# A transformer layer's attention outputs kept turned until a reworked last stage, and an opening that makes q, k, v of group 0 while weights are quantised

**Profile.** How to read it: one execution, slowest core, us unless ns; L and a number is a source line. 1 busy time by engine, 2 the same in 40 slices (tenths; PEclk the granted TensorE clock), 3 DMA queues, 4 the chain that set the end, 5 groups by cost and what they waited for, 6 DMA issues and landing times. The chain is left out here.

```text
span 2661.6 us, 55085 instructions
## 1 busy us (share of the span) xinstructions
PE 2495.5 (94%) x14690; PEld 1210.8 (45%) x14690; DVE 2259.2 (85%) x4939; ACT 1629.7 (61%) x3325; POOL 73.4 (3%) x263
## 2 busy tenths in 40 slices
PE   3699999999998799999999999999999999999979
PEld 1355555655555144344344344444444443433337
DVE  6889889889998798898888889888888988988803
ACT  2355445454553077777777777777777777767752
POOL 0000000000000100000000000000000000000000
PEclk9799999999999599999999999999999999999999
DMA  5021112112211502111112112012011111110017
GB/s 183 32 71 57 65 67 71 58 60 71 71 50 67 140 26 64 28 53 59 36 47 65 30 53 65 23 59 63 26 59 44 44 59 30 51 53 6 7 41 216
DMA packets 168616, 157.81 MB, mean 59 GB/s; under 512 B 47216, under 2 KB 147312, under 8 KB 168432
## 3 DMA queue, kind: packets, MB, share of 16 engines
q1 hardware_dynamic: 168288, 155.10, 19.2%
q10 hardware_dynamic: 144, 0.26, 0.0%
HBM read 95.81 MB, written 58.72 MB: 58 GB/s over the span
## 5 line engine op out<-in xcount | busy, mean ns | idle before, releaser
L1089 ACT ACTIVATE prob<-score 128x512 f32<-128x512 f32 (+3 forms) x2560 | 1158.6, 542 | 472.0 <-PE score L1018 252.1
L1161 DVE TENSOR_REDUCE top<-tile 128x1 f32<-128x512 f32 x1536 | 956.5, 682 | 98.8 <-PE tile L988 92.0
L1013 PE MATMUL score<-qs,ks 99*128 99x512 bf16 (+3 forms) x2560 | 810.9, 351 | 7.1 <-ACT prob L1089 3.1
L988 PE MATMUL tile<-ks,qs 96*128 96x512 bf16 (+3 forms) x2560 | 785.9, 356 | 22.7 <-DMA ks<-qkp 14.8
L1033 PE MATMUL acc<-prob,vs 128*32 128x512 f32 (+3 forms) x5120 | 537.9, 535 | 0.0
L1166 DVE CUSTOM_DVE_ANT_0 tile<-tile,mask 128x128 f32<-128x128 f32 (+3 forms) x1024 | 471.3, 520 | 57.1 <-PE tile L988 41.1
L1013 PEld LDWEIGHTS score<-qs,ks 99*128 99x128 bf16 x2560 | 246.3, 97 | 395.8 <-ACT prob L1089 209.1
L988 PEld LDWEIGHTS tile<-ks,qs 96*128 96x128 bf16 x2560 | 236.3, 98 | 318.4 <-DVE top L1161 101.5
L362 PE MATMUL gu<-wguT,xT 128*128 128x512 f32 (+1 forms) x768 | 315.0, 563 | 20.1 <-DVE hid L670 20.1
L1033 PEld LDWEIGHTS acc<-prob,vs 128*32 128x32 f32 x5120 | 130.3, 109 | 242.9 <-issue 139.3
L362 PEld LDWEIGHTS gu<-wguT,xT 128*128 128x128 f32 x768 | 145.2, 193 | 167.7 <-issue 125.2
(11 more groups left out here) (101 smaller groups left out, 1739.3 us busy)
## 6 DMA issues: line engine op xcount, KB each, us to landing
qkp<-parts SPq DMA_DIRECT2D x192, 128.0 KB
vscr<-vt SPq DMA_DIRECT2D x16, 1024.0 KB, 4.5
vs<-vscr SPq DMA_DIRECT2D x16, 1024.0 KB, 5.7
qs<-qkp SPq DMA_DIRECT2D x64, 192.0 KB, 3.4
ks<-qkp SPq DMA_DIRECT2D x64, 192.0 KB, 3.4
x_all<-in_x SPq DMA_DIRECT2D x16, 512.0 KB, 8.9
qs<-qkp SPq DMA_DIRECT2D x64, 128.0 KB, 3.1
ks<-qkp SPq DMA_DIRECT2D x64, 128.0 KB, 3.1
```

What stands on the lines that cost most here:

```text
L988: mm = nc.tensor.matmul(bank[:, h * width:(h + 1) * width], qs[par][0:ROWS, h0 + h, q0:q0 + P], ks[par][0:ROWS, h0 + h, k0:k0 + width], st ...
L1013: mm = nc.tensor.matmul(bank[:, 0:width], ks[par][0:ROWS_M, h, kb * P:(kb + 1) * P], qs[par][0:ROWS_M, h, qb * GROUP + off:(qb + 1) * GROU ...
L1089: nc.scalar.activation(prob[:, k % PROB_SLOTS, 0:width], score[:, k % SCORE_SLOTS, 0:width], ACT.Exp, scale=HEAD ** -0.5).then_inc(probs_r ...
L1161: nc.vector.tensor_reduce(top[:, j, h0, c:c + 1], bank, AX.X, ALU.max).then_inc(tile_taken, 1)
```

**Starting point.**

| | before |
|---|---|
| time, median of 3 runs | 2662.52 us (2662.07 to 2663.43) |
| time of the profiled execution | 2663.43 us |
| its span | 2661.6 us |
| busy PE / DVE / ACT over the span | 2495.5 / 2259.2 / 1629.7 us |
| busy PE / DVE / ACT from 950 to 2400 us (attention) | 1436.45 / 1293.91 / 1064.33 us of 1450 |
| first product of group 0's hidden rows on VectorE | starts at 98.6 us |
| normalising of the last attention output | starts at 2573.83 us |

**Task.**

```python
def fp4_quant_dequant(x):                      # blocks of 16 along the last dim
    scale = jnp.maximum(jnp.max(jnp.abs(xb), axis=-1, keepdims=True) / 6.0, 1e-12)
    idx = jnp.searchsorted(_MID, jnp.abs(xb / scale))
    return _GRID[idx] * jnp.sign(xb / scale) * scale

xn = layernorm(x)
q, k, v = heads(xn @ Wq.T), heads(xn @ Wk.T), heads(xn @ Wv.T)
scores = where(causal, rope(q) @ rope(k).T / sqrt(16), min)
attn = (softmax(scores) @ v).merge_heads() @ Wo.T
ffn = fp4_linear(silu(fp4_linear(xn, w_gate)) * fp4_linear(xn, w_up), w_down)
out = x + attn + ffn
```

**Modification.** Opening: the weights and the identity that q, k, v need are loaded on ScalarE's queue; TensorE makes the turned x and q, k, v of group 0 before the turned gate weights; the weights are rounded in the shorter form that the activations use, with the magnitude on ScalarE; the down weights are turned at the end of this lead; the statistics of the other groups are taken in two parts around the rounding of the down weights.

Attention: the accumulated bank is copied to SBUF and stored as it is, still turned and undivided, sums among its rows; the transposes and the normalising go. ORDER is a new string with as many letters of each kind. In the last round the sums of batches 0 to 2 and six of sixteen groups of outputs are loaded into buffers that are free by then; the reciprocals are split into three bfloat16 parts on GpSimd and go through DRAM to another layout.

Last stage: a matmul with a 0/1 matrix spreads the reciprocals over the rows of each head, VectorE scales the turned outputs with them, and a product with Wo follows directly. Its loads are issued at the start, ten groups of outputs on ScalarE's queue. The diff is cut: blank lines and, in the opening and the last stage, most of the removed lines are left out.

```diff
...
+        def down_blocks(i):
+            return (i, i + 1) if i < 4 else (i,)
+        flat = [a.rearrange("p a b -> p (a b)") for a in (silu[:], turned[:], nscale[:], wdT[:])]
+        gate_rows = [wgu_raw[:, rows, :].rearrange("p r k -> p (r k)") for rows in GU_ROWS]
+        hT_flat = hT[:].rearrange("p a b c -> p (a b c)")
+        weights = [(gate_rows[0], flat[0], hT_flat, flat[2]), (gate_rows[1], flat[1], flat[3], scale[:]),
+                   (wd_raw[:].rearrange("p k i -> p (k i)"), flat[0], hT_flat, flat[2])]
...
+            pe.wait_ge(qkv_loaded, 2 * 16)
+            for kind, t, ahead in lead[:BEFORE_XQ]:
                 job(None, None, kind, t, ahead)
+            pe.wait_ge(w_quantised, 2)
+            for k in range(KT):
+                turn_gate(k)
+            for kind, t, ahead in lead[BEFORE_XQ:]:
+                job(None, None, kind, t, ahead)
+            pe.wait_ge(w_taken, KT)
+            pe.wait_ge(pads_set, 2)
             wait_taken(pe, None, None, ("xq", 0, 0))
...
+            def weight_magnitude(n):
+                piece, room, magic_room, _ = weights[n]
+                w = piece.shape[1]
+                act.wait_ge(w_scaled, n + 1)
+                nc.scalar.activation(magic_room[:, 0:w], room[:, 0:w], ACT.Abs, scale=MAGIC).then_inc(w_magic, 1)
+            def take_gate(k):
+                act.wait_ge(w_turned, k + 1)
+                nc.scalar.copy(wguT[:, k, :], gu[:, k, 0:GU]).then_inc(w_taken, 1)
...
+            act.wait_ge(vt_set, 1)
+            lead_taken(("x", 0), ("x", 1))
+            weight_magnitude(0)
+            lead_taken(("qk", 0), ("qk", 1))
+            weight_magnitude(1)
+            lead_taken(("qk", 2), ("qk", 3), ("v", 0))
+            magnitude(0, 0, HALF * DIM)
+            take_gate(0)
+            magnitude(1, 1, HALF * DIM)
+            take_gate(1)
+            lead_taken(("xq", 0), ("xq", 1))
+            weight_magnitude(2)
+            lead_taken(("wd", 0), ("wd", 2), ("wd", 4), ("wd", 5))
...
+            def scale_w(n):
+                piece, room, _, scales = weights[n]
                 w = piece.shape[1]
                 b = w // FP4_BLOCK
+                fp4_scaled(nc, link, piece, amax[:, 0:b], scales[:, 0:b], inv[:, 0:b], room[:, 0:w]).then_inc(w_scaled, 1)
+            def round_w(n):
+                piece, room, magic_room, scales = weights[n]
+                w = piece.shape[1]
+                dve.wait_ge(w_magic, n + 1)
+                fp4_rounded(nc, link, room[:, 0:w], magic_room[:, 0:w], scales[:, 0:w // FP4_BLOCK], piece
+                            ).then_inc(w_quantised, 1)
+                dve.wait_ge(w_quantised, n + 1)
+            def statistics(tiles):
                 for t in tiles:
                     last = nc.vector.bn_stats(stats[:, t, :], x_all[:, t, :])
                 link(last)
...
+            dve.wait_ge(x_first, 16)
+            statistics(range(0, GT))
+            variances(range(0, GT))
+            reciprocals(range(0, GT), 1)
+            for n in range(2):
+                dve.wait_ge(gu_loaded[n], 16)
+                scale_w(n)
+                dve.wait_ge(w_scaled, n + 1)
+            for n in range(2):
+                round_w(n)
+            nc.vector.memset(wdT[64:P, IT - 1, :], 0.0).then_inc(pads_set, 1)
             scale_x(0, 0, 0)
             scale_x(0, 1, 1)
             round_x(0, 0)
             round_x(1, 1)
+            dve.wait_ge(w_loaded, 16)
+            dve.wait_ge(xq_ready, 2)
+            scale_w(2)
+            dve.wait_ge(x_loaded, (GROUPS - 1) * 16)
+            statistics(range(GT, 3 * GT))
+            round_w(2)
+            statistics(range(3 * GT, TILES))
+            variances(range(GT, TILES))
             rope_products(0, None)
-            dve.wait_ge(x_loaded, (GROUPS - 1) * 16)
-            variances(range(GT, TILES))
             reciprocals(range(GT, TILES), 2)
...
+def load_sums(sp, d, dst, b, loaded):
+    for qb in range(QB):
+        src = d["oscr"][:, b * QB + qb].rearrange("h (k r) c -> h k r c", r=VW)[:, :, HEAD, :]
+        sp.dma_start(dst[qb * HEADS:(qb + 1) * HEADS, :], src).then_inc(loaded, 16)
+def batch_recips(d, p, batches):
+    return d["rscr"][p, batches].rearrange("b g h c -> (g h) b c")
+def turned_groups(flat):
+    return [flat[:, n:n + KT * GROUP].rearrange("p (k c) -> p k c", c=GROUP) for n in range(0, flat.shape[1], KT * GROUP)]
+def load_turned(eng, d, dst, g, k, loaded):
+    for h in range(HGS // KT):
+        src = d["oscr"][k * HGS // KT + h, g].rearrange("(k r) c -> k r c", r=VW)[:, 0:HEAD, :]
+        rows = slice(h * HG * HEAD, (h + 1) * HG * HEAD)
+        eng.dma_start(dst[rows, k, :], src).then_inc(loaded, 16)
+def load_recips(eng, d, recips, b, loaded):
+    for p in range(PARTS):
+        eng.dma_start(recips[p * HEADS:(p + 1) * HEADS], d["rscr"][p, b].rearrange("q h c -> h q c")
+                      ).then_inc(loaded, 16)
+def split_recips(pool, nc, links, base, rest, parts):
+    nc.gpsimd.tensor_copy(parts[0], rest).then_inc(links, 1)
+    pool.wait_ge(links, base + 1)
+    nc.gpsimd.tensor_tensor(rest, rest, parts[0], ALU.subtract).then_inc(links, 1)
+    pool.wait_ge(links, base + 2)
+    nc.gpsimd.tensor_copy(parts[1], rest).then_inc(links, 1)
+    pool.wait_ge(links, base + 3)
+    return nc.gpsimd.tensor_tensor(parts[2], rest, parts[1], ALU.subtract)
...
+                        if more is False and e[1] == 1:
+                            for stored in out_stored:
+                                await_on(sp, sp_passed, stored, it * (QB // 2 * 16) + 1)
+                            await_on(sp, sp_passed, scores_ready, it * HEAD_STEPS)
+                            for b in range(BATCH - 1):
+                                load_sums(sp, d, sums[:, b, :], b, sums_loaded)
+                            for g, dst in enumerate(ahead):
+                                for k in range(KT):
+                                    load_turned(sp, d, dst, g, k, ahead_loaded)
...
+            await_on(sp, sp_passed, pick_ready, 1)
+            await_on(sp, sp_passed, recips_split, 1)
+            for p in range(PARTS):
+                sp.dma_start(batch_recips(d, p, slice(0, BATCH - 1)), sum_parts[:, p, :, :]).then_inc(recips_stored, 16)
+            await_on(sp, sp_passed, recips_stored, PARTS * 16)
+            for b in range(BATCH - 2):
+                load_recips(sp, d, recips[:, b * QB:(b + 1) * QB, :], b, recips_loaded)
+            await_on(sp, sp_passed, ahead_loaded, len(ahead) * HGS * 16)
+            await_on(sp, sp_passed, recips_loaded, (BATCH - 2) * PARTS * 16)
...
-            def out_turn(it, more, e):
-                pe.wait_ge(acc_taken, it * QB + e[1] + 2)
-                bank = tile_slot(it, more, e)
-                for t in range(GT):
-                    mm = nc.tensor.transpose(bank[:, t * P:(t + 1) * P], acc_sb[:, t * P:(t + 1) * P], identf[:])
-                mm.then_inc(tile_full, 1)
...
             def take_acc(it, e):
                 act.wait_ge(pv_done, it * STEPS + e[1] + 1 + PROB_STEPS)
-                nc.scalar.copy(acc_sb[:], acc[:]).then_inc(acc_taken, 1)
+                qb = e[2]
+                act.wait_ge(out_stored[qb % 2], it * (QB // 2 * 16) + qb // 2 * 16 + 1)
+                nc.scalar.copy(acc_sb[:, qb % 2, :], acc[:]).then_inc(acc_taken, 1)
...
-            def normalise(it, more, e):
-                qb = e[1]
-                dve.wait_ge(tile_taken, place(it, more, e)[0] + TILE_SLOTS)
-                sums = tile_bank(it, more, e).rearrange("p (t e) -> p t e", e=VW)
-                link(nc.vector.reciprocal(recip[:], sums[:, :, HEAD]))
-                dve.wait_ge(out_stored[qb % 2], it * (QB // 2 * 16) + qb // 2 * 16 + 1)
-                nc.vector.tensor_tensor(ot[:, qb % 2], sums[:, :, 0:HEAD],
-                                        recip[:].unsqueeze(2).broadcast_to([P, GT * HG, HEAD]),
-                                        ALU.mult).then_inc(tile_taken, 1)
...
+            dve.wait_ge(sums_loaded, (BATCH - 1) * QB * 16)
+            nc.vector.reciprocal(sums, sums).then_inc(recips_ready, 1)
...
+            load_sums(sp, d, sums[:], BATCH - 1, sums_loaded)
+            load_recips(sp, d, last_recips[:, 0:QB, :], BATCH - 2, recips_loaded[0])
+            for g in range(GROUPS):
+                if g == 2:
+                    sp.wait_ge(recips_split, 1)
+                    for p in range(PARTS):
+                        sp.dma_start(batch_recips(d, p, slice(BATCH - 1, BATCH)).rearrange("p b c -> p (b c)"),
+                                     sum_parts[:, p, :]).then_inc(recips_stored, 16)
+                if g == 4:
+                    sp.wait_ge(recips_stored, PARTS * 16)
+                    load_recips(sp, d, last_recips[:, QB:2 * QB, :], BATCH - 1, recips_loaded[1])
+                sp.wait_ge(prod_taken, (g + 1) * GT)
+                sp.dma_start(rows[g], y[g % Y_SLOTS][:]).then_inc(y_stored[g % Y_SLOTS], 16)
+            for stored in y_stored:
```

(96 more changed lines are left out.)

236 lines of the change are left out of this document (81 added, 155 removed).

**Predicted.** The prediction took TensorE as the limit in attention and VectorE in the opening, with the last stage almost all TensorE. Attention 40, opening 21 and last stage 13 made 74 us off 2662.5, so 2589 us, range 2565 to 2614.

**After the run.** The kernel now needs 1.0% less time.

The changed kernel takes 2635.03 us (2633.98 to 2636.0, four runs) against 2662.3 us; the ratio is 0.9898, 95% interval 0.9885 to 0.991. The profiled execution took 2636.0 us, its span is 2634.1 us. So 27 us came off, where 74 were forecast.

The account below looks back on a forecast made before the run.

Parts of the forecast that it names:

- Opening, 21 us forecast: Opening: closed waits for magnitudes and shorter rounding of weights give back 21 us; the statistics stay.
- VectorE's waits for ScalarE of 14.2 and 1.9 us: Opening: VectorE's waits for ScalarE's magnitudes should close once projections are made during quantisation.
- about 5 had been assumed without a row: Opening: the shorter rounding drops about 5 us more.
- Attention, 40 us forecast: Attention: taking the transposes off TensorE, the limit, saves about 40 us over 64 outputs.
- 64 outputs give back about 40 us: Attention: with TensorE the limit, removing four transposes from each of 64 outputs saves about 40 us.
- 0.6 to 0.73 us each: Attention: TensorE time per output for the transposes, the upper figure with the wait for the copy feeding them.
- if the new interleaving is as tight as the old one: Attention: condition on the 40 us; otherwise TensorE waits 5 to 6 us more per round, ending at about 2715 us.
- Last stage, 13 us forecast as a gain: Last stage: transposes and first load's wait go, spreading products and scalings come in; net 13 us saved.
- the two engines share about 3.5 us for each group: Last stage: TensorE and VectorE together need about 3.5 us a group, some 56 us for sixteen.
- The sum behind the 13: Last stage: 87 us from the last output before, some 56 us for sixteen groups, about 7 and 3 us given back.
- The round trip of the first reciprocals: Ahead of the last stage: first batches' reciprocals, stored and read back behind the last output, cost about 7 us.
- the last reciprocal: Last stage: the last reciprocal costs another 3 us of the gain.

**Why the prediction was wrong.**

The direction was right; 74 us were forecast and 27 came. Of the 47 us that are missing, 17 are a wait in the last attention round, about 8 a gain per round that was over-sized, and 22 the last stage, which lost 9 us instead of giving 13. The main cause is the new loads of attention outputs, for which the prediction had no price in either stage. In the last attention round those of six groups, together with the sums (the prefetch), are issued ahead of a small transfer that TensorE needs, and TensorE waits 17.0 us; in the last stage those of the other ten groups arrive too late. Named with four heads as their slowest dimension they end in 4 small packets each, which by that count means 4 of the 16 DMA engines; named with sixteen rows there they end in 16, and the forty loads of the last stage hold their queue 0.62 us each in the median instead of 1.78. With the loads named in that order and the prefetch moved behind the small transfer, and nothing else changed but the matching order of two constants, the kernel took 2607.8 us instead of 2635.0: 16.8 us less in attention and 10.0 in the last stage.

**Opening, 21 us forecast: right.** The first hidden rows of group 0 start 21.1 us earlier, and the kernel before with the new opening alone took 2641.5 us, 20.7 us less. VectorE's waits for ScalarE of 14.2 and 1.9 us closed as foreseen, and quantising the weights took VectorE 27.7 us instead of 33.6, 5.9 less, where about 5 had been assumed without a row.

**Attention, 40 us forecast, 15.5 us measured from first to last copy.** The step that failed is "64 outputs give back about 40 us", and in two ways.
- Its size. The transposes and the wait beside them were put at 0.6 to 0.73 us each; a round of four outputs got 1.98 us shorter (102.68 to 100.70 us), 0.5 us an output, about 32 us in all. That TensorE is the limit was read from its busy share, 1436 us of 1450. That share cannot carry it: in 300 us of attention TensorE shows 297.9 us busy before, 296.2 in the changed kernel, and 296.1 with the transposes gone but the old order of steps kept, where little was gained. Added work decides it. Under the new order of steps, the new string ORDER, TensorE is the limit: twelve extra products a round cost 2.58 us, all of their work, while 2.7 us of extra work on VectorE cost 0.28. The condition "if the new interleaving is as tight as the old one" carried more than it seemed to. With the old string the same removal brought only 0.48 us a round, and the new string with the transposes kept cost 0.40 us more than the old. Neither half of the change earns the gain; the two together do. What holds the rounds up under the old string is not shown.
- A cost that was not in the sum: the 17.0 us in the last round. The prediction had no term for what stands behind the prefetch in SyncE's order. A row of maxima that was ready at 2472.7 us was issued from 2484.2 us on. With the prefetch issued after that row, and nothing else changed, the kernel took 2616.7 us, 18 us less, and the last round 99.2 us instead of 115.8. With the prefetch left in its place and only its rows named in the other order, the wait was 2.5 us: the prefetch took 8.5 us less to issue, and the row came in sooner behind it.

**Last stage, 13 us forecast as a gain, 9.0 us measured as a loss** (89.5 us from the last copy to the end before, 98.5 after). The step that failed is "the two engines share about 3.5 us for each group". The sum behind the 13 does not close either: 87 us less 56 for sixteen groups, less the 10 given back, leave 21, so some 8 us are in it without a name.
- TensorE's pace is 4.19 us a group (3.72 for sixteen products and the spreading ones between), not 3.5, for which the prediction shows no working. Before, a tile took about 1.085 us where nothing held it up, 4.3 a group. The work as such got hardly cheaper.
- The round trip of the first reciprocals, put at 7 us, and the last reciprocal, put at 3, were both foreseen. The gap ahead of the first product is 12.9 us, against 10.4 before. The first two groups take 17.4 us where 8.4 would be the later pace: TensorE's granted clock has fallen while it stood still for 11 us (0.62 of full speed in the mean from 2546 to 2566 us, so mostly at the lower of its levels of 1.2 and 2.4 GHz; 1.00 from 2566 to 2615 us), and VectorE waits 5.6 us for the last sums before its reciprocal of 3.3 us lets it add anything. With the round trip ahead of the last output and the last reciprocal behind two groups, on top of the mended loads, the gap fell from 12.9 to 5.0 us, the two groups from 14.3 to 9.8 us, and the kernel from 2607.8 to 2595.5 us. The clock alone is not the cause: with the loads mended and TensorE kept busy through the gap by products that nothing reads, the first group took its full-speed 3.72 us for the products, but TensorE then waited 5.66 us for VectorE, and the kernel, at 2610.1 us, was no faster.
- For the loads of ten groups the prediction had no term at all. They took 62 us to issue, and the chain that ended last runs through them. With their rows named in the other order, sixteen rows outermost, the stretch from the third group to the last product is 57 us instead of 64.

With the loads mended and both round trips of reciprocals moved, the last stage takes 76.8 us, 12.7 us less than before the change. So the gain that was forecast for it is there, but for a different kernel: the stage as written loses it to its own loads and to the two small chains of reciprocals.

Not settled: the fifteenth round, which runs outside the loop, takes 101.3 to 106.1 us in kernels that differ little from the changed one, and 110.1 in the kernel before; what sets it is not shown.

**What to carry to other kernels.**

A prefetch is not free because its engine is idle: look at what stands behind it in the same queue's order, and put it after the last small transfer that someone waits for. Look at the slowest dimension of both sides of a transfer, and name the same rows in another order if it is small. When work is taken out of a schedule that was tuned around it, tune the schedule again before judging the removal, and judge both together.

**What the runs showed of the hardware.**

- Naming the 64 rows of a load as 16 by 4 instead of 4 by 16 took the small packets in the trace from 4 to 16 a load, and the median time on ScalarE's queue from 1.78 to 0.62 us, with the same 2560 packets of 2048 bytes for forty loads. The first sixteen loads of the prefetch on SyncE's queue took 0.55 us each with 4 small packets and 0.59 with 16 (medians), so a few such loads tell nothing; a long row of them does.
- A small transfer issued behind those loads landed late as well: the four transfers of a row of maxima, 3 KB each, were issued from 2484.2 to 2487.6 us, and TensorE's product that needed them began at 2494.4 us, 6.8 us later; behind the same loads with 16 small packets each it began 1.1 us after the last issue.
- A reciprocal of 64x512 on VectorE took 3.35 us and one of 64x1536 took 9.73 us, against 0.68 us for a product of 128x512: 6.3 to 6.5 ns for each element of a row, against 1.3.
- After 11 us without work TensorE's sixteen products took 6.60 us instead of 3.72, and after 3.1 us without work, in the kernel with the loads mended and the reciprocals moved, 5.17 us. With extra products in the gap they took 3.72 us; behind the wait of 5.66 us that followed it was 6.62 us again. There the granted clock was 1.00 from 2530 to 2536 us and 0.66 in the ten microseconds behind it, a mean of its two levels, 1.2 and 2.4 GHz.
